# Top-k attention: head sums from the found values, one power for deviations and sums, 32-row scores, a repeated bias product

## The chip, the core and the metric

The kernel runs on one core of a Trainium2 chip. A core has five engines with a queue of instructions each, which meet only at semaphores: TensorE (PE) multiplies matrices out of SBUF into PSUM, VectorE (DVE), ScalarE (ACT) and GpSimd (POOL) work on rows of 128 partitions, and SyncE (SP) issues transfers. The metric is the device time of one launch in microseconds, the median of the runs.

## The reference

The program is a decoder stack on 64 sequences of 64 tokens with 128 channels: 4096 tokens, which the kernel holds as 32 tiles of 128 tokens (two sequences each). The change lies in the second attention. Its part that matters here is

```python
scores = jnp.einsum('bthd,bghd->bhtg', Q, K) / np.sqrt(DH)      # 4 heads of 32, 64 context rows
topv, topi = jax.lax.top_k(scores, K_TOP)                       # K_TOP = 32
probs = jax.nn.softmax(topv, axis=-1)
attn = jnp.zeros_like(scores).at[bi, hi, ti, topi].set(probs)
attn_mean = attn.mean(axis=1)
c_t = jnp.einsum('btg,bgd->btd', attn_mean, V) * text_mask[..., None]
x = layernorm(x_text, g_norm_in, b_norm_in)
scale_in, shift_in = jnp.split(c_t @ W_film_in + b_film_in, 2, axis=-1)
x = x * (1.0 + mod_gate * scale_in) + mod_gate * shift_in
```

so for each token and head the 32 largest of 64 scores are found, their softmax is spread back to its places, the heads are averaged, and the context that results gives a scale and a shift ("film") for the normalised token. A state-space convolution over the modulated tokens follows.

## The kernel before

`attention_ssm` runs over the 32 tiles, and each engine has its own loop, written out in the order in which it shall work; a step of a loop works on several tiles at once. There is no planner: the order of calls in `dve_step`, `act_step`, `pe_step` and `pool_step` is the order on the engines.

For tile t VectorE finds the 32 largest of each head in four rounds of `max` (8 values) and `match_replace` (these 8 become TAKEN), L1703 and L1709. Then it multiplies the exponentials with "is TAKEN" (L1744, here called the selection), sums each head over 64 columns (`head_sums`, L1750) and takes the reciprocal (L1752). The 8 values of each round go to `m8`.

ScalarE copies results out of PSUM and does the exponentials. In step t it copies the scores of tile t+1 (L1859) and the values of t (L1868), multiplies the reciprocals with the text mask (L1848), scales the selected exponentials of t-1 by them (L1851, four heads), copies the turned tile t+2 (L1873) and its keys (L1831: four products with a column that is one for a head's 32 channels and else zero, so that `kbd` holds the keys once for each head), copies the turned weights of t-1 (L1892), takes the exponentials of t (L1879), and copies the context of t-1 (L1896), the query of t+2 (L1837), the normalised tile t+3 (L1843) and the film of t-1 (L1902, L1903).

TensorE computes scores (L1967, against `kbd`: 128 rows, 256 columns), values (L2004), the turn of the normalised tile (L1949), keys (L1954), the film's bias (L1988, a row of ones against the bias row), the sum of the four turned heads' weights (L1975), the context (L1983), the query (L1959) and the film product (L1992), which adds to the bias in the same PSUM bank.

GpSimd negates the largest score (L1559), adds the mask to the scores of tile t+1 (L1564, which VectorE waits for), normalises tile t+3 twice (L1541, L1543), copies the context rows of t+2 (L1524), takes the reciprocal deviations of t+4 by an addition and a power (L1530, L1532: 128x2), and modulates tile t-1 (L1551, L1554). In steps 0 to 12 it also issues `pool_pair`: two indirect gathers of the routed sublayer before (L1015), which VectorE adds to x ahead of a tile's first round in tiles 2 to 14 (`dve_pair`).

VectorE loops over two tiles at a time from tile 16 to 27, ScalarE and TensorE from 2 to 27; GpSimd's steps are all written out. Behind the stage VectorE has work for a later sublayer (`k.perturb`, L2277 to L2299) ahead of its copies of the convolution (L1770); GpSimd has 8 and 4 large additions (L1613, L1617); the convolution (L2059) starts when the last tile is modulated.

## Time and profile before

| | us |
|---|---|
| median of 3 runs | 1443.75 (1441.04 to 1445.06) |
| the profiled execution's own time | 1442.74 |
| its span, first to last instruction | 1441.0 |
| busy: PE, DVE, ACT, POOL | 1302.8, 1073.8, 900.9, 692.7 |
| mean granted TensorE clock | 0.967 of full speed |
| the stage that changes: first `max` to last modulation | 463.23 to 693.49 |

Busy time is an average over stages with different limits. What the change is worth is read in the stage itself: who waits for whom there, how far apart two tiles are, and what stands on the way from one tile to the next. Times in the rows below are microseconds from the start of the span; where a row has several instructions (xN), its length is from the first start to the last end.

### The profile page before, as it was taken

To read this page: it belongs to the slowest core of one execution; us is meant where nothing else is said; L and a number is where in the kernel's file an instruction comes from. 1 tells how busy PE (TensorE), PEld (TensorE's weight loads), DVE (VectorE), ACT (ScalarE), POOL (GpSimd) and SP (SyncE) were. 2 spreads that over 40 slices of the span, in tenths; PEclk is the share of its full clock that TensorE was granted. 3 is DMA by queue.
4 is the path that set the end of the run, shared out by engine and by line. 5 is a ranking of instruction groups with operands and counts; after the bars stand their busy time and mean duration, and the time that the engine had idled before them with its cause. 6 is when DMAs were issued, how large, how long until landed. Compare 5 with 4: busy or idle time off the path is not lost.

```text
span 1441.0 us, 48806 instructions
## 1 busy us (share of the span) xinstructions
PE 1302.8 (90%) x17517; PEld 1002.8 (70%) x17517; DVE 1073.8 (75%) x4453; ACT 900.9 (63%) x1997; POOL 692.7 (48%) x1233
## 2 busy tenths in 40 slices
PE   6999999999866888888788899989999999999997
PEld 5788888888645444444555667677777777788885
DVE  5887888887452999999989544358899998766664
ACT  5666666566435877887133455545888898756553
POOL 3655555567463988664576221123334333433330
PEclk9999999999878999999999999989999999999999
DMA  8050000000443002600200100000000000000000
GB/s 197 3 131 0 0 0 1 3 26 15 127 148 112 20 19 70 132 0 1 68 4 1 39 0 0 0 1 2 3 1 0 1 3 3 2 10 7 7 16 23
DMA packets 67151, 43.14 MB, mean 30 GB/s; under 512 B 24746, under 2 KB 63492, under 8 KB 66884
## 3 DMA queue, kind: packets, MB, share of 16 engines
q1 hardware_dynamic: 58628, 33.97, 9.5%
q0 software_dynamic: 2048, 4.20, 0.9%
q10 hardware_dynamic: 6336, 3.15, 0.7%
q8 instruction: 84, 1.38, 0.4%
q14 instruction: 55, 0.45, 0.1%
HBM read 28.71 MB, written 12.58 MB: 29 GB/s over the span
## 4 chain that ended last, share of the span: by engine, by line
PE 36%; DVE 21%; ACT 7%; issue 6%; POOL 1%; SPq 1%; DMA 1%; DVEq 0%; ACTq 0%; POOLq 0%
DVE arena L1709 5%; PE ps L2332 4%; PE ps L2680 4%; DVE arena L1703 4%; PE ps L2323 4%; PE ps L2687 3%; PE ps L2761 3%; PE ps L2674 2%; PE ps L2741 2%; PE ps L2730 2%; PE ps L2749 2%; PE ps L2833 2%; DVE xn L682 1%; PE ps L2802 1%; ACT arena L2904 1%
## 5 line engine op out<-in xcount | busy, mean ns | idle before, releaser
L3193 POOL TENSOR_TENSOR arena<-arena 128x512 f32<-128x512 f32 x64 | 67.8, 1060 | 110.9 <-DVE arena L3115 110.9
L1709 DVE MATCH_REPLACE8 arena<-arena 128x64 f32<-128x64 f32 x512 | 101.8, 209 | 0.5 <-issue 0.2
L2185 DVE TENSOR_SCALAR_CACHE_REDUCE thr_hits<-thr_abs,thr_candidate 128x512 bf16<-128x512 f32 (+1 forms) x248 | 101.7, 475 | 0.0
L2680 PE MATMUL ps<-arena,toeplitz 96*128 96x128 f32 x512 | 72.2, 285 | 8.8 <-ACT arena L2914 6.0
L2332 PEld LDWEIGHTS ps<-arena,toeplitz 128*128 128x128 f32 x512 | 63.4, 192 | 21.8 <-issue 12.2
L1703 DVE MAX8 arena<-arena 128x8 f32<-128x64 f32 x512 | 76.1, 212 | 2.7 <-issue 1.9
L2405 ACT ACTIVATE toeplitz<-ps,arena 128x512 f32<-128x512 f32 x64 | 42.3, 685 | 56.8 <-PE ps L2323 56.7
L620 POOL TENSOR_TENSOR arena<-arena 128x1024 f32<-128x1024 f32 x32 | 61.4, 1919 | 31.0 <-DVE arena L561 31.0
L542 DVE TENSOR_REDUCE arena<-ps 128x16 f32<-128x1024 f32 x32 | 39.1, 1222 | 49.3 <-PE ps L361 49.2
L2680 PEld LDWEIGHTS ps<-arena,toeplitz 96*128 96x128 f32 x512 | 63.9, 196 | 14.4 <-issue 8.4
L390 PEld LDWEIGHTS ps<-arena 128*64 128x64 f32 x1024 | 60.3, 139 | 19.2 <-issue 11.0
L3167 POOL TENSOR_TENSOR ln_veps<-ln_mv,eps 128x1 f32<-128x1 f32 x64 | 12.2, 190 | 127.9 <-DVE ln_mv L2953 127.9
L2674 PE MATMUL ps<-xnT,toeplitz 128*128 128x128 f32 x512 | 69.8, 280 | 1.2 <-ACT xnT L2848 1.2
L2761 PE MATMUL ps<-arena 128*64 128x128 f32 x1024 | 67.8, 273 | 3.1 <-ACT arena L2860 3.1
L2687 PE MATMUL ps<-toeplitz,arena 96*64 96x256 f32 x512 | 70.3, 396 | 0.0
L2761 PEld LDWEIGHTS ps<-arena 128*64 128x64 f32 x1024 | 59.9, 136 | 14.8 <-ACT arena L2860 7.0
L2332 PE MATMUL ps<-arena,toeplitz 128*128 128x128 f32 x512 | 67.6, 277 | 1.0 <-ACT toeplitz L2405 1.0
L3089 DVE TENSOR_REDUCE arena<-ps 128x8 f32<-128x512 f32 x64 | 43.8, 685 | 32.8 <-PE ps L2749 32.6
L674 POOL TENSOR_TENSOR ln_veps<-ln_mv,eps 128x4 f32<-128x4 f32 x24 | 5.3, 220 | 128.0 <-DVE ln_mv L668 128.0
L341 PE MATMUL ps<-arena 96*128 96x128 f32 x512 | 65.2, 281 | 0.0
L390 PE MATMUL ps<-arena 128*64 128x128 f32 x1024 | 64.1, 277 | 1.2 <-ACT arena L461 1.2
L2674 PEld LDWEIGHTS ps<-xnT,toeplitz 128*128 128x128 f32 x512 | 63.8, 196 | 1.7 <-ACT xnT L2848 1.5
(472 smaller groups left out, 4108.0 us busy)
## 6 DMA issues: line engine op xcount, KB each, us to landing
toeplitz<-ssm_toeplitz_scratch SPq DMA_DIRECT2D x2, 2048.0 KB, 17.7
arena<-L_ffn_packed SPq DMA_DIRECT2D x24, 128.5 KB, 3.3
toeplitz<-L_ffn_packed SPq DMA_DIRECT2D x24, 128.5 KB, 2.2
f_rows<-arena SPq DMA_DIRECT2D x2, 1536.0 KB, 9.5
f_outs<-arena ACTq DMA_DIRECT2D x12, 256.0 KB, 2.5
ssm_toeplitz_scratch<-ssm_padded_kernel SPq DMA_DIRECT2D x1, 2048.0 KB, 11.5
out<-x_res SPq DMA_DIRECT2D x8, 256.0 KB, 2.3
arena<-ctx SPq DMA_DIRECT2D x2, 768.0 KB, 6.0
```

The costliest lines, as they stand in the source:

```text
L341: last = nc.tensor.matmul(ps[:, c // 4, c % 4 * P:(c % 4 + 1) * P], w_k[0:DC, c * P:(c + 1) * P], cg[0:DC, s, :], start=True, stop=True)
L390: last = nc.tensor.matmul(ps[64 * b:64 * b + 64, 2, 0:D], OT[:, b, c, :], w_o[:, b, c, :], start=(c == 0), stop=(c == C - 1))
L620: nc.gpsimd.tensor_tensor(PR_heads, PR_heads, rc.unsqueeze(2).to_broadcast([P, HEADS, CTX]), ALU.mult).then_inc(s_prob.sem, 1)
L1703: ins = V.max(m8[:, r, h, :], src[:, s, h, :])
L1709: ins = V.match_replace(W2[:, s, h, :], m8[:, r, h, :], src[:, s, h, :], TAKEN)
L2185: ins = V.tensor_scalar(self.hits[:, j, at:at + n], self.abs[:, at:at + n], self.cand[:, c:c + 1].bitcast(F32), 0.0, ALU.is_ge, ALU.add, a ...
L2332: last = nc.tensor.matmul(ps[:, 3 + x % 2, j * P:(j + 1) * P], hT[:, u % 3, j * P:(j + 1) * P], w2[:, x, c, :], start=(c == 0 and j == 0), ...
L2674: last = T_.matmul(ps[:, 1, c * P:(c + 1) * P], weights[phase].q[:, c * P:(c + 1) * P], xnT[:, s * P:(s + 1) * P], start=True, stop=True)
L2680: last = T_.matmul(ps[:, 0, c * P:(c + 1) * P], weights[phase].k[0:DC, c * P:(c + 1) * P], cg[0:DC, s, :], start=True, stop=True)
L2687: last = T_.matmul(ps[64 * m:64 * m + 64, 5, 256 * b:256 * b + 256], cg[0:DC, s, b * CTX:(b + 1) * CTX], by_parity[0:DC, m, :, :], start=T ...
L2761: last = T_.matmul(ps[64 * m:64 * m + 64, 0, 0:D], OT[:, m, c, :], w_o[:, m, c, :], start=(c == 0), stop=(c == C - 1))
L3193: G_.tensor_tensor(probs, probs, rc[:, s, :].unsqueeze(2).to_broadcast([P, heads, CTX]), ALU.mult).then_inc(s_prob.sem, 1)
```

## The change

The sums no longer come from the selected exponentials. `m8` holds the 32 found values of each head of two tiles; ScalarE takes their exponentials in place, with the accumulator giving the sum (`act_sums`, four instructions of 32 columns), at the head of its next step. The sums land beside the two variances of tile t+3 in `raw`, and GpSimd raises all six columns to -0.5 or -1 in one `pow` (`inverses`), then multiplies the four reciprocals with the text mask (`mask_inverse`), which ScalarE did. ScalarE's scaling waits for that. The first maxima of a tile wait until the sums of the tile two before have been read from `m8`.

The scores are eight products of 32 rows and 64 columns into columns 384 to 447 of PSUM banks 0 to 3, so that the keys are one copy (`kT`); since these banks also hold the turned tile, the query and the keys, their copies are waited for. The normalised tile is written to `U` directly, and ScalarE's copy goes. The film product and its copies come one step later, at the head of the step; TensorE's loop is written out. The bias product is issued twice, the first time for nothing that is kept. On GpSimd the norms and the pair stand ahead of the mask addition, and the modulation comes one step later.

```diff
-    kbd = cv.f32(2, 2, H, CTX)
+    kT = cv.f32(2, P)
     W = cv.f32(2, H, CTX)
     W2 = cv.f32(2, H, CTX)
     EX = cv.f32(2, H, CTX)
-    m8 = cv.f32(4, H, 8)
-    nm, sums, rec = cv.f32(2, H), cv.f32(2, H), cv.f32(2, H)
+    m8 = cv.f32(2, H, 4, 8)
+    nm, rec = cv.f32(2, H), cv.f32(2, H)
+    powers, raw, inv = cv.f32(2 + H), cv.f32(2, 2 + H), cv.f32(2, 2 + H)
...
-    def rstd(e, t, s):
-
-        two, rs = k.veps[:, 0, 2 * s:2 * s + 2], k.rstd[:, 0, 2 * s:2 * s + 2]
+    def add_eps(e, t, s):
+
         e.wait_ge(ln_mv_done.sem, ln_mv_done.at(t + 1))
-        nc.gpsimd.tensor_tensor(two, k.mv[:, 0, s, 1:2].to_broadcast([P, 2]), k.eps2[:], ALU.add).then_inc(ln_ve_done.sem, 1)
+        nc.gpsimd.tensor_tensor(raw[:, s, 0:2], k.mv[:, 0, s, 1:2].to_broadcast([P, 2]), k.eps2[:], ALU.add).then_inc(ln_ve_done.sem, 1)
+
+    def first_rstd(e, t, s):
+
+        add_eps(e, t, s)
         e.wait_ge(ln_ve_done.sem, ln_ve_done.at(t + 1))
-        nc.gpsimd.tensor_tensor(rs, two, k.half[:, 0:2], ALU.pow).then_inc(ln_rstd_done.sem, 1)
+        nc.gpsimd.tensor_tensor(inv[:, s, 0:2], raw[:, s, 0:2], powers[:, 0:2], ALU.pow).then_inc(inv_done.sem, 1)
+
+    def inverses(e, t, s):
+
+        e.wait_ge(ln_ve_done.sem, ln_ve_done.at(t + 4))
+        e.wait_ge(sum_done.sem, sum_done.at(t))
+        nc.gpsimd.tensor_tensor(inv[:, s, :], raw[:, s, :], powers, ALU.pow).then_inc(inv_done.sem, 1)
+        mask_inverse(e, t - 1, s)
+
+    def last_inverses(e, t, s):
+
+        e.wait_ge(sum_done.sem, sum_done.at(t))
+        nc.gpsimd.tensor_tensor(inv[:, s, 2:], raw[:, s, 2:], powers[:, 2:], ALU.pow).then_inc(inv_done.sem, 1)
+        mask_inverse(e, t - 1, s)
+
+    def mask_inverse(e, t, s):
+        e.wait_ge(inv_done.sem, inv_done.at(t + 5))
+        nc.gpsimd.tensor_scalar(rec[:, s, :], inv[:, s, 2:], tmask[:, t:t + 1], None, ALU.mult).then_inc(r_done.sem, 1)
 
     def norm(e, t, s):
 
-        e.wait_ge(ln_rstd_done.sem, ln_rstd_done.at(t + 1))
-        if not (isinstance(t, int) and t < 2):
-            e.wait_ge(xt_full.sem, xt_full.at(t - 1))
-            e.wait_ge(u_kept.sem, u_kept.at(t - 1))
-        e.nop(nofuse=True)
-        nc.gpsimd.tensor_scalar(k.xn[:, s, 0, :], k.x[:, t, :], k.mv[:, 0, s, 0:1], k.rstd[:, 0, 2 * s:2 * s + 1],
+        e.wait_ge(inv_done.sem, inv_done.at(t + 1))
+        nc.gpsimd.tensor_scalar(U[:, t, :], k.x[:, t, :], k.mv[:, 0, s, 0:1], inv[:, s, 0:1],
                                 ALU.subtract, ALU.mult).then_inc(ln_out_done.sem, 1)
-        nc.gpsimd.tensor_scalar(XS[:, t, :], k.x[:, t, :], k.mv[:, 0, s, 0:1], k.rstd[:, 0, 2 * s + 1:2 * s + 2],
+        nc.gpsimd.tensor_scalar(XS[:, t, :], k.x[:, t, :], k.mv[:, 0, s, 0:1], inv[:, s, 1:2],
                                 ALU.subtract, ALU.mult).then_inc(b_out.sem, 1)
 
...
 
         o = 1 - s
         negate_max(e, t, s)
+        if t > 0 and more(t, 3):
+            add_eps(e, t + 3, o)
+            inverses(e, t, o)
+        elif t > 0:
+            last_inverses(e, t, o)
+        else:
+            first_rstd(e, 3, 1)
+        if more(t, 3):
+            norm(e, t + 3, o)
+        if t < route.PAIRS:
+            route.pool_pair(e, t)
         if more(t, 1):
             mask_scores(e, t + 1, o)
-        if more(t, 3):
-            norm(e, t + 3, o)
         if more(t, 2):
             e.wait_ge(v_full.sem, v_full.at(t + 1))
-            e.nop(nofuse=True)
             ctx_copy(t + 2, s)
-        if isinstance(t, int) and t < route.PAIRS:
-            route.pool_pair(e, t)
-        if more(t, 4):
-            rstd(e, t + 4, s)
-        if not (isinstance(t, int) and t == 0):
-            modulate(e, t - 1, o)
+        if t > 1:
+            modulate(e, t - 2, s)
...
+            if r == 0 and half == 0 and not (isinstance(t, int) and t < 2):
+                e.wait_ge(sum_done.sem, sum_done.at(t - 1))
+                e.nop(nofuse=True)
             for h in (2 * half, 2 * half + 1):
-                ins = V.max(m8[:, r, h, :], src[:, s, h, :])
+                ins = V.max(m8[:, s, h, r, :], src[:, s, h, :])
...
-        head_sums(e, t, s)
-
-    def head_sums(e, t, s):
-        V = nc.vector
-        e.wait_ge(sel_done.sem, sel_done.at(t + 1))
-        V.tensor_reduce(sums[:, s, :], EX[:, s, :, :], AX.X, ALU.add).then_inc(n_step.sem, 1)
-        e.wait_ge(n_step.sem, n_step.at(2 * t + 1))
-        V.reciprocal(rec[:, s, :], sums[:, s, :]).then_inc(n_step.sem, 1)
...
 
         e.wait_ge(k_full.sem, k_full.at(t + 1))
-        for h in range(H):
-            last = nc.scalar.activation(kbd[:, s, :, h, :], ps[:, 2, 0:P].rearrange("p (b j) -> p b j", b=2), ACT.Copy,
-                                        scale=head_of[:, h:h + 1])
-        last.then_inc(k_laid.sem, 1)
+        nc.scalar.copy(kT[:, s, :], ps[:, 2, 0:P]).then_inc(k_laid.sem, 1)
...
+    def act_sums(e, t, s):
+
+        e.wait_ge(tk.sem, tk.at(16 * t + 16))
+        if not (isinstance(t, int) and t < 2):
+            e.wait_ge(inv_done.sem, inv_done.at(t + 3))
+        for h in range(H):
+            found = m8[:, s, h, :, :].rearrange("p r n -> p (r n)")
+            last = nc.scalar.activation(found, found, ACT.Exp,
+                                        bias=nm[:, s, h:h + 1], scale=SCALE, accum_out=raw[:, s, 2 + h:3 + h])
+        last.then_inc(sum_done.sem, 1)
+
+    def act_scale(e, t, s):
+
+        e.wait_ge(r_done.sem, r_done.at(t + 1))
+        e.wait_ge(sel_done.sem, sel_done.at(t + 1))
...
     def act_step(e, t, s):
 
         o = 1 - s
-        film = not (isinstance(t, int) and t == 0)
+        chosen = not (isinstance(t, int) and t == 0)
+        if chosen:
+            act_sums(e, t - 1, o)
+        if more(t, 2):
+            e.wait_ge(xt_full.sem, xt_full.at(t + 3))
+            nc.scalar.copy(k.xnT[:, s, 0:P], ps[:, 0, 0:P]).then_inc(xt_laid.sem, 1)
+            act_keys(e, t + 2, s)
+        if not (isinstance(t, int) and t < 2):
+            act_film(e, t - 2, s)
         if more(t, 1):
             act_scores(e, t + 1, o)
         e.wait_ge(v_full.sem, v_full.at(t + 1))
         nc.scalar.copy(vs[0:CTX, s, :, :].rearrange("p b d -> p (b d)"), ps[0:CTX, 4, 0:2 * D]).then_inc(v_laid.sem, 1)
-        if film:
+        if chosen:
             act_scale(e, t - 1, o)
         if more(t, 2):
-            e.wait_ge(xt_full.sem, xt_full.at(t + 3))
-            nc.scalar.copy(k.xnT[:, s, 0:P], ps[:, 0, 0:P]).then_inc(xt_laid.sem, 1)
-            act_keys(e, t + 2, s)
-        if film:
-            act_turned(e, t - 1, o)
+            act_query(e, t + 2, s)
         e.wait_ge(nm_done.sem, nm_done.at(t + 1))
         for h in range(H):
             last = nc.scalar.activation(EX[:, s, h, :], W[:, s, h, :], ACT.Exp, bias=nm[:, s, h:h + 1], scale=SCALE)
         last.then_inc(e_done.sem, 1)
-        if film:
+        if chosen:
+            act_turned(e, t - 1, o)
+        if chosen:
             act_context(e, t - 1, o)
-        if more(t, 2):
-            act_query(e, t + 2, s)
-        if more(t, 3):
-            act_keep_u(e, t + 3, o)
-        if film:
-            act_film(e, t - 1, o)
...
     def pe_query(e, t, s):
         e.wait_ge(xt_laid.sem, xt_laid.at(t + 1))
         e.wait_ge(q_laid.sem, q_laid.at(t))
+        if not (isinstance(t, int) and t < 2):
+            e.wait_ge(s_laid.sem, s_laid.at(t))
+            e.nop(nofuse=True)
         T.matmul(ps[:, 1, 0:P], wq, k.xnT[:, s, 0:P], start=True, stop=True).then_inc(q_full.sem, 1)
 
     def pe_scores(e, t, s):
         e.wait_ge(q_laid.sem, q_laid.at(t + 1))
         e.wait_ge(k_laid.sem, k_laid.at(t + 1))
         e.wait_ge(s_laid.sem, s_laid.at(t))
+        if more(t, 1):
+            e.wait_ge(xt_laid.sem, xt_laid.at(t + 2))
+            e.wait_ge(k_laid.sem, k_laid.at(t + 2))
         e.nop(nofuse=True)
         for b in range(2):
-            last = T.matmul(ps[64 * b:64 * b + 64, 3, 0:H * CTX], qT[:, s, 64 * b:64 * b + 64], flat(kbd[:, s, b, :, :]), start=True, stop=True)
+            toks = slice(64 * b, 64 * b + 64)
+            for h in range(H):
+                rows = slice(DH * h, DH * h + DH)
+                last = T.matmul(ps[toks, h, SC:SC + CTX], qT[rows, s, toks], kT[rows, s, toks], start=True, stop=True)
...
     def pe_film_bias(e, t):
         e.wait_ge(f_laid.sem, f_laid.at(t))
+        for n in range(1):
+            T.matmul(ps[:, 7, :], first_row, wfraw, start=True, stop=True)
         T.matmul(ps[:, 7, :], first_row, wfraw, start=True, stop=False)
...
     def pe_step(e, t, s):
 
         o = 1 - s
-        film = not (isinstance(t, int) and t == 0)
+        chosen = not (isinstance(t, int) and t == 0)
+        if more(t, 2):
+            pe_turn(e, t + 2, s)
+            pe_keys(e, t + 2, s)
+        if not (isinstance(t, int) and t < 2):
+            pe_film(e, t - 2, s)
         if more(t, 1):
             pe_scores(e, t + 1, o)
...
-            pe_turn(e, t + 2, s)
-            pe_keys(e, t + 2, s)
-        if film:
+            pe_query(e, t + 2, s)
+        if chosen:
             pe_film_bias(e, t - 1)
             pe_attn(e, t - 1, o)
             pe_context(e, t - 1, o)
-        if more(t, 2):
-            pe_query(e, t + 2, s)
-        if film:
-            pe_film(e, t - 1, o)
```

What this moves on GpSimd, in a step that has a pair. Before (L1559 is the negation of the maxima, L1564 the mask addition, L1541 and L1543 the norms, L1524 the context copy, L1015 the pair, L1530 and L1532 the addition and the power, L1551 and L1554 the modulation):

```order
L1559 TENSOR_SCALAR arena<-arena 128x4
L1564 TENSOR_TENSOR arena<-arena 128x256
L1541 TENSOR_SCALAR xn<-x_res,ln_mv,ln_rstd 128x128
L1543 TENSOR_SCALAR arena<-x_res,ln_mv,ln_rstd 128x128
L1524 COPY arena<-ctxT 128x128
L1015 DMA arena<-f_outs,arena 128x128 x2
L1530 TENSOR_TENSOR ln_veps<-ln_mv,eps_of_two_norms 128x2
L1532 TENSOR_TENSOR ln_rstd<-ln_veps,minus_half 128x2
L1551 TENSOR_TENSOR arena<-arena 128x128
L1554 TENSOR_TENSOR arena<-arena 128x128
```

After (L1574 the negation, L1528 the addition, L1540 the power, L1551 the text mask, L1556 and L1558 the norms, L1579 the mask addition, L1523 the context copy, L1566 and L1569 the modulation):

```order
L1574 TENSOR_SCALAR arena<-arena 128x4
L1528 TENSOR_TENSOR arena<-ln_mv,eps_of_two_norms 128x2
L1540 TENSOR_TENSOR arena<-arena 128x6
L1551 TENSOR_SCALAR arena<-arena 128x4
L1556 TENSOR_SCALAR arena<-x_res,ln_mv,arena 128x128
L1558 TENSOR_SCALAR arena<-x_res,ln_mv,arena 128x128
L1015 DMA arena<-f_outs,arena 128x128 x2
L1579 TENSOR_TENSOR arena<-arena 128x256
L1523 COPY arena<-ctxT 128x128
L1566 TENSOR_TENSOR arena<-arena 128x128
L1569 TENSOR_TENSOR arena<-arena 128x128
```

The mask addition, second in the step before, is eighth now, behind the power, the norms and the pair; the power has six columns, and one 128x4 instruction is new.

On TensorE, one step in the middle of the stage. Before (L1967 scores, L2004 values, L1949 turn, L1954 keys, L1988 bias, L1975 turned weights, L1983 context, L1959 query, L1992 film):

```order
L1967 MATMUL ps<-arena 64x256 x2
L2004 MATMUL ps<-arena 64x128 x2
L1949 MATMUL ps<-ident,xn 128x128
L1954 MATMUL ps<-ctxT,arena 128x128
L1988 MATMUL ps<-arena,ssm_cross_product 128x512
L1975 MATMUL ps<-ident,arena 64x128 x4
L1983 MATMUL ps<-arena 128x64 x2
L1959 MATMUL ps<-xnT,arena 128x128
L1992 MATMUL ps<-arena 128x512
```

After (L1967 turn, L1972 keys, L2021 film, L1994 scores, L2038 values, L1980 query, L2016 and L2017 bias, L2002 turned weights, L2010 context):

```order
L1967 MATMUL ps<-ident,arena 128x128
L1972 MATMUL ps<-ctxT,arena 128x128
L2021 MATMUL ps<-arena 128x512
L1994 MATMUL ps<-arena 64x64 x8
L2038 MATMUL ps<-arena 64x128 x2
L1980 MATMUL ps<-xnT,arena 128x128
L2016 MATMUL ps<-arena,ssm_cross_product 128x512
L2017 MATMUL ps<-arena,ssm_cross_product 128x512
L2002 MATMUL ps<-ident,arena 64x128 x4
L2010 MATMUL ps<-arena 128x64 x2
```

The film product has moved from the end of a step to the head of the next, the query from behind the context to ahead of the bias, and between the query and the turned weights there are two products of 512 columns where there was one.

## Rows read from the trace of the kernel before

**Rows 1.** Stretches: length, busy PE PEld DVE ACT POOL, clock, DMA share, GB/s.
```profile
463.00:570.00 107.00, 84.92 (x421) 48.32 (x419) 103.64 (x820) 84.43 (x320) 94.14 (x158) 0.95 0.10 27
570.00:684.00 114.00, 97.41 (x478) 54.73 (x477) 108.83 (x891) 91.80 (x358) 67.64 (x136) 0.96 0.24 51
```

**Rows 2.** Order of time, VectorE: start, length; selections of tiles 1, 14, 31.
```profile
475.44 0.43 DVE L1744 SCALAR_TENSOR_TENSOR arena<-arena 128x256 f32<-128x256 f32 x1
...
569.21 0.43 DVE L1744 SCALAR_TENSOR_TENSOR arena<-arena 128x256 f32<-128x256 f32 x1
...
624.47 0.42 DVE L1750 TENSOR_REDUCE arena<-arena 128x4 f32<-128x256 f32 x1
...
625.09 0.61 DVE L1703 MAX8 arena<-arena 128x8 f32<-128x64 f32 x4
...
684.38 0.42 DVE L1744 SCALAR_TENSOR_TENSOR arena<-arena 128x256 f32<-128x256 f32 x1
```

**Rows 3.** Order of time, GpSimd, one step with a pair.
```profile
477.97 0.25 POOL L1559 TENSOR_SCALAR arena<-arena 128x4 f32<-128x4 f32 x1
...
478.90 0.80 POOL L1541 TENSOR_SCALAR xn<-x_res,ln_mv,ln_rstd 128x128 f32<-128x128 f32 x1
...
480.90 1.09 POOL L1015 DMA_INDIRECT arena<-f_outs,arena  x1 [0.18 <-issue]
...
483.27 0.22 POOL L1530 TENSOR_TENSOR ln_veps<-ln_mv,eps_of_two_norms 128x2 f32<-128x2 f32 x1
483.57 0.72 POOL L1532 TENSOR_TENSOR ln_rstd<-ln_veps,minus_half 128x2 f32<-128x2 f32 x1
484.28 0.45 POOL L1551 TENSOR_TENSOR arena<-arena 128x128 f32<-128x128 f32 x1
...
485.30 0.24 POOL L1559 TENSOR_SCALAR arena<-arena 128x4 f32<-128x4 f32 x1
```

**Rows 4.** Groups of instructions, GpSimd: powers of 2 and 4 columns.
```profile
L676 POOL TENSOR_TENSOR ln_rstd<-ln_veps,minus_half 128x4 f32<-128x4 f32 x24 | 24.8, 1032 | 1.9
...
L1532 POOL TENSOR_TENSOR ln_rstd<-ln_veps,minus_half 128x2 f32<-128x2 f32 x32 | 23.2, 724 | 2.5
```

**Rows 5.** Order of time, TensorE, a tile of the second part.
```profile
625.57 1.02 PE L1988 MATMUL ps<-arena,ssm_cross_product 128*128 128x512 f32 x2
627.00 1.09 PE L1975 MATMUL ps<-ident,arena 128*64 128x128 f32 x8 [0.41 <-ACT arena L1851]
628.48 0.63 PE L1983 MATMUL ps<-arena 64*128 64x64 f32 x4 [0.40 <-issue]
629.04 0.49 PE L1959 MATMUL ps<-xnT,arena 128*128 128x128 f32 x2
```

**Rows 6.** Order of time, TensorE, first attention: 64-row products.
```profile
209.67 1.16 PE L361 MATMUL ps<-arena 64*64 64x64 f32 x64
```

**Rows 7.** Order of time, ScalarE, the tile of rows 5.
```profile
625.01 0.37 ACT L1859 COPY arena<-ps 128x256 f32<-128x256 f32 x1
...
625.88 1.06 ACT L1851 ACTIVATE arena<-arena 128x64 f32<-128x64 f32 x4
...
628.12 0.26 ACT L1892 COPY arena<-ps 64x128 f32<-64x128 f32 x1
```

**Rows 8.** Line view, VectorE's readout: ns least, median, most.
```profile
L2185 DVE DVE_READ_ACCUMULATOR thr_hits<-thr_abs,thr_candidate x248: 76/81/88, 28.1 to 367.1; 128x1 f32 x124
```

**Rows 9.** Groups of instructions, ScalarE: its smallest.
```profile
L1924 ACT ACTIVATE table_preload<-minus_half 128x1 f32<-128x1 f32 x1 | 0.2, 203 | 0.0
```

**Rows 10.** Order of time, TensorE and VectorE, behind the stage.
```profile
690.85 1.88 PE L2046 MATMUL ps<-arena,ident 128*128 128x512 f32 x4
...
693.59 15.13 PE L2059 MATMUL ps<-arena,toeplitz 64*64 64x32 f32 x512 [0.86 <-issue]
...
697.44 1.12 DVE L2277 TENSOR_SCALAR arena<-thr_abs,thr_found 128x4 f32<-128x4 f32 x1
...
712.91 4.27 DVE L1770 COPY arena<-ps 128x512 f32<-128x512 f32 x7
```

55 lines of the change are left out of this document (25 added, 30 removed).

## The prediction

> **What bounds the kernel now.** I read the share of each engine by stretch first, since the change touches only the top-k attention, which lies between 463 and 694 us of the span. VectorE is busy 103.64 of 107 us up to 570 and 108.83 of 114 us after that; GpSimd is at 94.14 of 107 in the first stretch and at 67.64 of 114 in the second [rows 1]. So the stage has two parts with different neighbours: in the first, GpSimd also gathers two tiles of the sublayer before in each step (the pairs), and VectorE adds them; in the second it does not. Then I read VectorE in order of time, by the one selection that each tile has: 475.44 (tile 1), 569.21 (tile 14) and 684.38 (tile 31) [rows 2]. That is 93.77 us for 13 tiles, 7.21 each, with pairs, and 115.17 us for 17 tiles, 6.77 each, without. VectorE sets the pace in both, but the queues behind it are close. One whole GpSimd step of the first part, from one negation of the maxima to the next, takes 485.30 - 477.97 = 7.33 us with no gap longer than that of an issue [rows 3]: GpSimd is as full as VectorE, and gets through the part only by falling behind a little. The third queue is a loop between ScalarE and TensorE, which the reader finds by following one tile: the scaled weights (625.88) let TensorE turn them (627.00), a copy (628.12) lets the context product start (628.48), and so on into the film product [rows 5, 7].
>
> **The change part by part.**
>
> VectorE loses the sum over 64 values and the reciprocal: 625.09 - 624.47 = 0.62 us a tile [rows 2]. Its new wait, of a tile's first maxima for the sums of the tile two before, has a whole tile of slack and costs nothing as long as ScalarE is less than a tile late; all of VectorE's tile is queued behind it. If VectorE went on setting the pace, 31 tiles would give 19 us. It does not, by the two sums that follow.
>
> GpSimd, first part. Of the 7.33 us of a step, the power of two columns holds 0.71, from 483.57 to 484.28 [rows 3]. After the change it is a power of six columns, and behind it stands the multiplication by the text mask, 128x4 like the negation, for which I take 0.22 of that one's 0.25 [rows 3]; all else in the step is issued as before in another order. The power is the unknown. With 2 columns it takes 724 ns, with 4 it takes 1032 [rows 4], so 154 ns a column, and 6 columns come to 1.34. Bounds: 0.72, if the two new pairs of columns were free, and three times 0.724 = 2.17. I take 1.34, since both rows lie on that line's lower end. The multiplication has to wait for its end, some 0.10, as the power now waits for the addition ahead of it (483.27 + 0.22 to 483.57 [rows 3]). The step: 7.33 - 0.71 + 1.34 + 0.10 + 0.22 = 8.28 us, against 7.33. The mask addition, which lets VectorE start the next tile, now stands behind the power, the norms and the pair, so GpSimd's step is handed to VectorE in full: a tile costs 8.28 in place of 7.21. Steps 2 to 12 are such steps (0 and 1 lack the modulation, step 0 the wide power): 11 x 1.07 = **+11.8 us**. What was hidden before by letting GpSimd fall behind has no cover any more.
>
> ScalarE and TensorE, second part. ScalarE loses three of four key products, the copy of the normalised tile and the small multiplication, and gets four exponentials of 32 columns with a sum. Now 4 exponentials or scalings of 64 columns take 1.06 [rows 7], 0.265 or less each; for 32 columns I take 0.22. The readout of the sum is shown on VectorE alone, where it is an instruction of 81 ns; ScalarE's smallest instruction takes 203 ns [rows 8, 9]. Bounds 0 and 0.20 each; I take 0.08. Sums: 4 x 0.30 = 1.20. The order is what matters. TensorE's queue in a step is now turn, keys, film (two tiles back), scores, values, query, both bias products, turning of the weights, context. The scores wait for the key copy of the tile ahead, which stands behind the sums on ScalarE; the sums stand behind the copy of the context; the context stands behind both bias products. That closes a loop inside one step. With a hand-over of 0.08 between engines (between the copy's end at 628.12 + 0.26 and 628.48 lie 0.10, between 625.88 + 1.06 and 627.00 lie 0.06 [rows 5, 7]):
> - context's end to its copy, and on to the next instruction: 0.25
> - sums 1.20, the copies of the turned tile and of the keys 0.42 (one such copy is 0.26 [rows 7], and they overlap), hand-over 0.08
> - scores: 8 products, 16 halves, at 1.16 us for 64 halves [rows 6] 0.29, end of the last 0.15, hand-over, copy 0.37 [rows 7], hand-over: 0.97
> - query 0.40 of its 0.49 [rows 5]
> - two bias products: one takes 1.02 [rows 5], two of that shape 1.88 [rows 10], so one more costs 0.86, and the two hold the queue for 1.72
> - turning 1.09 [rows 5], hand-overs and copy 0.42 [rows 7], context 0.63 [rows 5]
>
> Sum 7.18 us. That is the pace of the second part, since VectorE would need 6.77 - 0.62 = 6.15, and GpSimd without the pair (480.90 to 483.27 and the 0.18 ahead of it [rows 3]) 8.28 - 2.55 = 5.73. Bounds: 6.85 with a free readout (then the film product stands in TensorE's way instead), 7.66 with 0.20. 17 x (7.18 - 6.77) = **+7.0 us**. In the first part the same loop lies under GpSimd's 8.28.
>
> The 32-row scores weigh little in the loop, 0.29, by the 64-row form. The Trainium skill (TensorEngine Tiling (Array Packing), Key Properties) says that a change of the tiling mode drains TensorE. The trace has such changes in each tile already, and the 64-row context product starts 0.10 us after the copy that it waits for [rows 5, 7], so I see no drain to price; if each of the two new changes a tile cost the 0.15 with which the last product ends, the 17 tiles would add 5 us by that rule.
>
> The end of the stage. The last tile's chain gets sums, a 4-column power and the multiplication in place of the reduction and the reciprocal, about +0.9, and both bias products now stand between the context and the film product, about +1.4; and the sums of the last tile start late, as ScalarE is behind VectorE by then, up to 2. I take **+4 us** (bounds 2 and 6).
>
> What gives some back. The convolution starts when that chain ends (693.59) and ends at 708.72, but its results are copied by VectorE only from 712.91 to 717.18 [rows 10], since VectorE has other work in between which GpSimd's additions after the stage stretch (a 128x4 operation takes 1.12 us there [rows 10]). After the change VectorE ends its last tile some 17 us later and the convolution some 23 later, so VectorE has about 5 us more ahead of those additions, in which such operations are short. The copies then end soon after the convolution: at best one copy, 0.61, behind it, 7.8 us less than the 8.46 now; at worst slowed by GpSimd, 6 less. I take **-7 us**.
>
> Sum: 11.8 + 7.0 + 4 - 7 = +15.8 on the profiled execution's 1442.74 us (span 1441.0), which is 1.0 below the median of the runs shown: 1458.5, so **1458 us**. Everything ahead of the stage and behind the copies moves unchanged; the four small fills less in the preparation lie beside TensorE's work and cost or give nothing.
>
> **The rivals.**
> - The wide power is cheap: 0.72 as two columns. The first part then has 7.66 a tile, 11 x 0.62 = 6.8 less: 1451. For it: a fixed part of some 0.42 us in both rows; against it: the straight rise from 2 to 4.
> - The readout costs a whole instruction, or TensorE falls to its lower level inside the loop. At 7.66 a tile the second part costs 8 more: 1466. For it: in the loop every delay counts, and the readout is nowhere shown on ScalarE.
> - The second part runs at VectorE's pace. The place is the queue ahead of the turning: if the second bias product lay wholly in a wait that is there anyway, and the sums were as short as plain copies, the loop would fall below 6.15, and from there VectorE decides. Then 17 x (6.15 - 6.77) = -10.5 in place of +7.0, the end +2 in place of +4: 11.8 - 10.5 + 2 - 7 = -3.7, 1439. For it: TensorE still waits 0.41 ahead of the turning now [rows 5]; against it: 1.03 would have to go from the sum of 7.18, and the wait is only 0.41.
> - The change frees VectorE and nothing else moves: GpSimd's mask addition is late only by what VectorE got free, and the time stays at 1443. Against it: 8.28 is a sum of GpSimd's own work, not of waits.
>
> **How the numbers follow.** My sum as it stands 0.57, cheap power 0.11, dear readout or lower clock 0.16, VectorE's pace 0.08, no change 0.08. The range goes from the cheap power with a free readout (1451 - 5.6, about 1446) to the dear readout with a power somewhat above the line (1466 + 5): 1446 to 1471. A measurement of this kernel tells 0.3%, 4.3 us, from no change. Faster by more than that needs the third rival a bit beyond its price: 0.06. Within it: no change, the rest of the third, and a little of the cheap power, 0.12. Slower: 0.82.
>
> **What would show it.** In the profile after: VectorE's selections 8.2 to 8.3 us apart while there are pairs, with idle time that ends on GpSimd's mask addition; the power of 6 columns at about 1.34; about 7.2 apart after that, with VectorE waiting and TensorE going from the query through two bias products into the turning without a wait; copies of the convolution right behind its end. It would be wrong if selections stood 6.2 apart in the second part, if the power took 0.8 or 2, or if a sum took 0.25 or 0.5 a head.

## The result and the profile after

The changed kernel takes 1469.38 us (median of 4 runs, 1465.79 to 1470.86) against 1444.41 for the kernel before (1441.04 to 1445.27): 1.0174 times as long, 95% interval 1.0147 to 1.0201. Its profiled execution has 1467.89 us with a span of 1466.2, that of before 1442.74 with 1441.0: the 25.2 us between the two spans are what has to be found.

First the same two stretches as in [rows 1], the columns as there.

```profile
470.00:580.00 110.00, 84.56 (x558) 48.07 (x558) 86.86 (x702) 72.03 (x327) 97.56 (x156) 0.95 0.06 17
580.00:700.00 120.00, 97.42 (x673) 55.80 (x673) 96.86 (x811) 87.81 (x396) 83.81 (x157) 1.00 0.27 58
```

VectorE was busy 97% and 95% of the two stretches before and is at 79% and 81% now. In the first GpSimd is the fullest engine; in the second no engine is full, though TensorE and VectorE are busy for four fifths of it. The order of time on VectorE answers [rows 2], by the selections of tiles 1, 14, 28 and 31:

```profile
478.65 0.43 DVE L1765 SCALAR_TENSOR_TENSOR arena<-arena 128x256 f32<-128x256 f32 x1
...
585.58 0.45 DVE L1765 SCALAR_TENSOR_TENSOR arena<-arena 128x256 f32<-128x256 f32 x1 [0.19 <-ACT arena L1898]
...
693.50 0.46 DVE L1765 SCALAR_TENSOR_TENSOR arena<-arena 128x256 f32<-128x256 f32 x1 [1.63 <-ACT arena L1898]
...
714.30 0.42 DVE L1765 SCALAR_TENSOR_TENSOR arena<-arena 128x256 f32<-128x256 f32 x1 [0.81 <-ACT arena L1898]
```

Tiles 1 to 14 take 106.93 us in place of 93.77. Tiles 14 to 28 take 107.92, 7.71 each, and the last three 20.80; before these were 95.36 (6.81 each) and 19.81. VectorE now waits, in the second part for ScalarE's exponentials (L1898), which are late themselves.

In the first part the order of time on GpSimd answers [rows 3]: one step, from one negation (L1574) to the next.

```profile
523.79 0.23 POOL L1574 TENSOR_SCALAR arena<-arena 128x4 f32<-128x4 f32 x1
...
524.27 1.36 POOL L1540 TENSOR_TENSOR arena<-arena 128x6 f32<-128x6 f32 x1
525.74 0.31 POOL L1551 TENSOR_SCALAR arena<-arena 128x4 f32<-128x4 f32 x1
...
527.79 1.10 POOL L1015 DMA_INDIRECT arena<-f_outs,arena  x1 [0.17 <-issue]
...
530.27 0.73 POOL L1579 TENSOR_TENSOR arena<-arena 128x256 f32<-128x256 f32 x1
...
532.13 0.24 POOL L1574 TENSOR_SCALAR arena<-arena 128x4 f32<-128x4 f32 x1
```

That is 8.34 us without a wait for another engine; the mask addition (L1579) is near its end. The power of six columns is 1.36. The list of waits from 487 to 570 us (total, times, longest) shows VectorE's maxima waiting for that addition:

```profile
DVE arena L1724 <- POOL arena L1579: 13.4, 8, 1.8
```

In the second part one turn of the loop between ScalarE and TensorE reads like this (all engines, order of time), from one context product (L2010) to the next; it answers [rows 5, 7].

```profile
640.58 0.63 PE L2010 MATMUL ps<-arena 64*128 64x64 f32 x4 [0.40 <-issue]
...
641.24 0.27 ACT L1911 COPY arena<-ps 128x128 f32<-128x128 f32 x1 [0.76 <-PE ps L2010]
...
641.65 0.32 ACT L1856 ACTIVATE arena<-arena 128x32 f32<-128x32 f32 x1
641.88 0.19 ACT L1856 ACTIVATION_READ_ACCUMULATOR arena<-arena 128x1 f32 x1
641.98 0.31 ACT L1856 ACTIVATE arena<-arena 128x32 f32<-128x32 f32 x1
...
643.03 0.26 ACT L1843 COPY arena<-ps 128x128 f32<-128x128 f32 x1
...
643.69 0.38 PE L1994 MATMUL ps<-arena 32*64 32x64 f32 x16 [1.01 <-ACT arena L1843]
...
644.33 0.37 ACT L1874 COPY arena<-ps 128x256 f32<-128x256 f32 x1 [0.49 <-PE ps L1994]
...
644.95 0.46 PE L1980 MATMUL ps<-xnT,arena 128*128 128x128 f32 x2 [0.30 <-ACT arena L1874]
...
645.25 1.02 PE L2016 MATMUL ps<-arena,ssm_cross_product 128*128 128x512 f32 x2
...
646.11 1.02 PE L2017 MATMUL ps<-arena,ssm_cross_product 128*128 128x512 f32 x2
...
647.06 1.09 PE L2002 MATMUL ps<-ident,arena 128*64 128x128 f32 x8
...
648.19 0.26 ACT L1907 COPY arena<-ps 64x128 f32<-64x128 f32 x1 [1.00 <-PE ps L2002]
...
648.55 0.63 PE L2010 MATMUL ps<-arena 64*128 64x64 f32 x4 [0.40 <-issue]
```

The four sums overlap, and so do the products that stand next to each other in TensorE's queue; everywhere else a row starts only when the one above has ended, with a gap. Four gaps are larger than counted: 0.41 from the start of the context's copy to the first sum (0.16 in the next tile), 0.40 from the key copy's end to the scores (0.25 in the next tile), 0.64 from the start of the scores to their copy, 0.25 from that copy's end to the query.

Behind the stage ([rows 10] before) the chain that ended last shows:

```profile
730.08 15.14 PE ps L2090 x512
745.24 0.70 DVE arena L1783
```

The convolution starts at 730.08, 15.8 us behind the last selection (9.2 before), and its last copy lies right behind its end. The account of the 25.2 us, by the same events in both traces:

| stretch | before | after | difference |
|---|---|---|---|
| up to the stage's first maxima | 463.23 | 465.64 | +2.4 |
| to the selection of tile 1 | 12.21 | 13.01 | +0.8 |
| tiles 1 to 14 | 93.77 | 106.93 | +13.2 |
| tiles 14 to 31 | 115.17 | 128.72 | +13.5 |
| last selection to convolution | 9.21 | 15.78 | +6.6 |
| convolution to the first row of the residual pass | 28.61 | 20.86 | -7.8 |
| from there to the end of the span | 718.8 | 715.3 | -3.5 |

The first and the last line lie in unchanged code. Both vary as much among the profiled executions of this document, which share that code: the first maxima start between 463.1 and 470.2 us, and the last stretch takes 714.9 to 718.8. In the last the granted clock goes with it: in the following sublayer 40 us that begin at 954 us have 0.92 before, and the same 40 us, which begin at 983 now, have 1.00.

### The profile page after: what moved, and what is told of

Read it like the earlier page. It is cut to its first block, busy times and chain, and to the rows that moved or that the text cites. A ratio compares the mean times of both kernels' runs of the same rounds, so it can differ in the third digit from the quotient of the medians.

```text
span 1466.2 us, 49546 instructions
## 1 busy us (share of the span) xinstructions
PE 1316.6 (90%) x17965; PEld 1011.2 (69%) x17965; DVE 1050.2 (72%) x4386; ACT 897.0 (61%) x2093; POOL 721.2 (49%) x1269
## 4 chain that ended last, share of the span: by engine, by line
PE 42%; ACT 8%; DVE 8%; POOL 7%; issue 6%; SPq 1%; DMA 1%; ACTq 0%; DVEq 0%; POOLq 0%
PE ps L2363 4%; PE ps L2711 4%; PE ps L2354 4%; PE ps L2718 3%; PE ps L2792 3%; PE ps L2705 2%; PE ps L2772 2%; PE ps L2761 2%; PE ps L2780 2%; POOL arena L1015 2%; PE ps L2864 2%; PE ps L2002 1%; PE ps L2016 1%; PE ps L2017 1%; DVE xn L682 1%
## 5 line engine op out<-in xcount | busy, mean ns | idle before, releaser
L370 PE MATMUL ps<-arena 96*64 96x512 f32 x256 | 64.0, 612 | 0.7 <-issue 0.5
```

The lines of the kernel that those rows point to most:

```text
L370: last = nc.tensor.matmul(ps[64 * m:64 * m + 64, 6 + b, :], cg[0:DC, s, 64 * b:64 * b + 64], w_v_heads[0:DC, m, :, :], start=True, stop=True)
```

## The experiments

The pace of a part is read in each profile as above, from the selections of tiles 1, 14 and 28. Where nothing else is said the kernel is the changed one with the edit shown; a ratio is always to the kernel before, run beside it.

### The second bias product: in the changed kernel, and alone

```
     def pe_film_bias(e, t):
         e.wait_ge(f_laid.sem, f_laid.at(t))
-        for n in range(1):
-            T.matmul(ps[:, 7, :], first_row, wfraw, start=True, stop=True)
         T.matmul(ps[:, 7, :], first_row, wfraw, start=True, stop=False)
```

> The changed kernel with one film bias product again in place of two. Theory (the ScalarE-TensorE loop sets the second part, 7.71 us a tile as measured): the second product holds TensorE's queue 0.86 us between query and turning, so the selections of the second part come to 6.85 apart; 16 tiles give 13.8 us and the end 0.9: about 1455. The first part stays at 8.3, which is GpSimd's. Rival (clock): without the filler TensorE's granted clock falls below 1.00 in the second part, its products lengthen and the pace stays over 7.4: 1464 to 1469. Rival (cover): the second product lies in a wait, and nothing changes: 1469.

Measured: 1454.81 us (1451.61 to 1456.32), 1.0072 of before, interval 1.0044 to 1.0100. The second part goes at 6.89 (selections at 582.62 and 679.10 for tiles 14 and 28), the first at 8.18. The loop theory holds, to 0.04 a tile. The stretch from 590 to 680 us has a granted clock of 1.00 with one product as with two, so the second product buys nothing there. More than half of what the change costs is this one product.

The same two lines added to the kernel before:

> The kernel before with the second film bias product alone. Theory (VectorE sets the pace there, and the turning waits 0.41 us behind one bias product): of 0.86 us a tile 0.4 lies in that wait, the other 0.45 delays ScalarE's part of the loop, which has slack against VectorE's 6.77: 0 to 2 us, 1444 to 1447. Rival (the loop has no slack): 17 to 30 times 0.45, 1452 to 1458. Rival (clock): the second part's granted clock rises from 0.96 to 1.00 and the time falls by some us: 1440.

Measured: 1443.61 us against 1443.83, ratio 1.0006, interval 0.9983 to 1.0028; pace 7.24 and 6.81 against 7.21 and 6.81 without it. The clock rival does not hold either: from 590 to 680 us the granted clock is 1.00 here and 0.94 in the trace of before, and the pace is the same. (The kernel before with one wait more, further down, has a single product and 1.00 there too, so the second product need not be what raised it.) The product is free where VectorE sets the pace, and costs 0.82 us a tile where the queue that holds it is part of the loop that does.

### The terms of the loop, one by one

Without the two empty instructions:

```
         if not (isinstance(t, int) and t < 2):
             e.wait_ge(s_laid.sem, s_laid.at(t))
-            e.nop(nofuse=True)
         T.matmul(ps[:, 1, 0:P], wq, k.xnT[:, s, 0:P], ...
...
             e.wait_ge(k_laid.sem, k_laid.at(t + 2))
-        e.nop(nofuse=True)
         for b in range(2):
```

> The changed kernel without the two empty instructions of TensorE behind the waits of the scores and of the query. Theory (late hand-overs): after the key copy's end 0.25 to 0.40 us pass until the scores, after the score copy's end 0.25 until the query, where 0.08 to 0.10 was counted; if the empty instruction makes that, both fall to 0.10 and the second part goes from 7.71 to about 7.35: 6 us less, 1463. Rival: the time lies in the waits themselves (five in a row ahead of the scores), and nothing changes: 1469.

Measured: 1462.63 us, ratio 1.0129 (1.0091 to 1.0166); second part 7.46. The order of time on ScalarE and TensorE:

```profile
646.58 0.26 ACT L1843 COPY arena<-ps 128x128 f32<-128x128 f32 x1
...
646.99 0.37 PE L1992 MATMUL ps<-arena 32*64 32x64 f32 x16 [0.50 <-ACT arena L1843]
...
647.60 0.37 ACT L1874 COPY arena<-ps 128x256 f32<-128x256 f32 x1 [0.21 <-DVE arena L1724]
...
648.12 0.46 PE L1979 MATMUL ps<-xnT,arena 128*128 128x128 f32 x2 [0.18 <-ACT arena L1874]
```

Both hand-overs are 0.15 now (646.84 to 646.99, 647.97 to 648.12), where they were 0.25 to 0.40 ahead of the scores and 0.25 ahead of the query. So the empty instruction was 0.10 to 0.25 of the one and 0.10 of the other. It is not as dear everywhere: the context product has one too, in the kernel before as well, and starts 0.10 behind its copy (648.19 + 0.26 to 648.55). What tells the places apart, the number of waits ahead perhaps, was not tried. The copy of the scores still starts 0.61 behind their start.

ScalarE's tiles written out in place of the loop over pairs of tiles:

```
-        pipelined_tiles(e, lambda t, s: act_step(e, t, s), tail=4)
+        for t in range(TILES):
+            act_step(e, t, t % 2)
```

> The changed kernel with ScalarE's tiles written out, nothing else. Theory (ScalarE's loop edge costs 0.25 us in every second tile of the second part, between the copy of the context and the sums): the selections come 7.55 to 7.6 apart in every tile, 7.71 to 7.58 on average, 1.7 us less: 1467 to 1468. Rival (the 0.25 is the wait for VectorE's last maxima, not the loop): the alternation stays, 1469.

Measured: 1464.82 us, ratio 1.0136 (1.0114 to 1.0158); second part 7.44, twice the gain expected.

```profile
628.90 0.27 ACT L1911 COPY arena<-ps 128x128 f32<-128x128 f32 x1 [0.76 <-PE ps L2011]
629.07 0.33 ACT L1856 ACTIVATE arena<-arena 128x32 f32<-128x32 f32 x1
...
630.96 0.38 PE L1995 MATMUL ps<-arena 32*64 32x64 f32 x16 [0.60 <-ACT arena L1843]
...
631.42 0.37 ACT L1874 COPY arena<-ps 128x256 f32<-128x256 f32 x1 [0.17 <-PE ps L1995]
```

The gap ahead of the sums is 0.17 in every tile: that was the loop's edge. What was not expected: the copy of the scores follows their start by 0.46 in place of 0.64. That copy has three waits ahead of it, and inside the loop their values come from registers. Whether it is the registers or the way in which the loop's instructions are brought in was not tried.

Without the summing output. This kernel leaves out the head sums: the places of the sums are filled with ones once, ahead of the stage, and the weights are scaled by a constant. So only its time is read, not its result.

```
-                                        bias=nm[:, s, h:h + 1], scale=SCALE, accum_out=raw[:, s, 2 + h:3 + h])
+                                        bias=nm[:, s, h:h + 1], scale=SCALE)
```

> The changed kernel without the summing output of ScalarE's 32-column exponentials, so it leaves out the head sums: the weights are scaled by a constant. Theory (a sum costs 0.306 us a head from start to start, of which 0.09 is the readout): four of them take 0.34 off the loop, the second part goes from 7.71 to about 7.37 and the time to 1464. Rival (the readout counts with its whole 0.19 us): 0.76 a tile, pace 6.95, 1457. Rival (the sums are not on the loop): pace 7.7, 1469. The first part stays at 8.3 in all three.

Measured: 1462.27 us, ratio 1.0115 (1.0092 to 1.0137); second part 7.34. The readout is an instruction of 0.19 us, but it overlaps the next exponential, and four of them cost 0.37 a tile, 0.09 each. The prediction's 0.08 stands; its rival of a dear readout does not.

### The loop shortened in three places at once

The edits are those of the first three diffs above, in one kernel: one bias product, no empty instructions, ScalarE's tiles written out.

> The changed kernel with one bias product, without the two empty instructions, and with ScalarE's tiles all written out in place of a loop over pairs of tiles. Theory (the terms of the loop add up): 6.89 as measured with one bias product, less 0.25 and less 0.12 for half a loop edge: 6.5 a tile in the second part, below the 6.8 of the kernel before; the first part stays at 8.2 to 8.3 by GpSimd; 1448. Rival (another chain is next, from the sums over GpSimd's wide power to the scaling and the turning): the pace stays at 6.7 or above, 1451.

Measured: 1453.35 us, ratio 1.0055 (1.0030 to 1.0080); second part 6.78, first 8.18. The rival was right in the pace. The three edits give 1.5 us more than one bias product alone, by the medians (the intervals overlap) and by the pace, which is 6.78 in place of 6.89 where the theory wanted 6.5; another chain is next. In the order of time:

```profile
640.10 0.31 ACT L1856 ACTIVATE arena<-arena 128x32 f32<-128x32 f32 x1
...
640.65 1.35 POOL L1540 TENSOR_TENSOR arena<-arena 128x6 f32<-128x6 f32 x1 [0.78 <-ACT arena L1856]
...
642.10 0.30 POOL L1551 TENSOR_SCALAR arena<-arena 128x4 f32<-128x4 f32 x1
...
642.52 1.06 ACT L1866 ACTIVATE arena<-arena 128x64 f32<-128x64 f32 x4 [0.20 <-POOL arena L1551]
...
643.63 1.09 PE L2001 MATMUL ps<-ident,arena 128*64 128x128 f32 x8 [0.37 <-ACT arena L1866]
...
645.94 0.33 ACT L1856 ACTIVATE arena<-arena 128x32 f32<-128x32 f32 x1
```

The sums release the wide power, this the mask product, this the scaling, this the turning, and the context behind it the next sums (639.17 and 645.94, 6.77 apart, as the selections). GpSimd's power is on this second loop with 1.45 us.

### The first part: what GpSimd's power holds up

The power on two columns, and reciprocals and mask product on VectorE:

```
-        nc.gpsimd.tensor_tensor(inv[:, s, :], raw[:, s, :], powers, ALU.pow).then_inc(inv_done.sem, 1)
-        mask_inverse(e, t - 1, s)
+        nc.gpsimd.tensor_tensor(inv[:, s, 0:2], raw[:, s, 0:2], powers[:, 0:2], ALU.pow).then_inc(inv_done.sem, 1)
...
         topk_round(e, t, s, 2)
+        if not (isinstance(t, int) and t == 0):
+            reciprocals(e, t - 1, o)
```

> The changed kernel with the power on 2 columns as before; the reciprocals of the sums and the product with the text mask go to VectorE behind the third round, two 128x4 instructions a tile. Theory (the first part is GpSimd's own work, 8.34 us a step without a gap): it loses 0.64 of the power and 0.41 of the multiplication, to 7.3, and then the loop's 7.7 decides in the first part too: 12 x 0.6 = 7 us less, 1462; the second part stays at 7.7. Rival (the ScalarE-TensorE loop already sets both parts): nothing in the first part, 1469. Rival (what VectorE gets back costs): the second part rises above 7.7.

Measured: 1470.17 us, ratio 1.0194 (1.0147 to 1.0241); first part 8.04 in place of 8.23, second 7.69. The first part moved by a third of what the theory wanted, and the time not at all: what was gained went again behind the convolution, from whose start to the residual pass 26.4 us pass here in place of 20.9, as GpSimd's additions meet VectorE's perturbed weights again. In the first part GpSimd's step had room now, but behind the third round the reciprocals come late. In the list of waits from 485 to 565 us (total, times, longest) ScalarE's scaling waits for VectorE's mask product (L1726), in each of ten tiles:

```profile
ACT arena L1862 <- DVE arena L1726: 12.5, 10, 1.5
```

So the edit was made again, with the reciprocals behind the second round and with the three edits that shorten the loop:

```
         topk_round(e, t, s, 1)
+        if not (isinstance(t, int) and t == 0):
+            reciprocals(e, t - 1, o)
         topk_round(e, t, s, 2)
```

> The same three edits, and with them the power on 2 columns and reciprocals and mask product on VectorE, now behind the second round in place of the third, so that ScalarE's scaling does not wait for them. Theory (GpSimd's own step of 7.3 us sets the first part once the loop is short): 13 tiles at 7.3 are 12 us less than with the wide power; the second part at VectorE's own 6.6; 1438. Rival (the first part hangs on the loop, and the wide power on GpSimd was cover): the first part stays near 8, 1447.

Measured: 1449.15 us, ratio 1.0021 (1.0003 to 1.0038); first part 7.66, second 6.65. The second part is as expected and faster than before's 6.81. The first part lies between the theories. The kernel of the section above differs from this one in nothing but the power and the reciprocals, and had 8.18: so GpSimd's wide power and mask product did hold the first part up, by 0.52 a tile. The time is nevertheless above both that were expected, as the stage's end keeps its longer chain (13.9 us from the last selection to the convolution, 9.2 before) and only 3.2 of the 7.8 us behind it come back (25.4 to the residual pass). In the first part VectorE is full again (busy 74.80 of 76.60 us from 487 to 563.6) although it has 0.62 less and 0.4 more to do than before. Its groups of instructions in the first part (count, busy, mean ns), of this kernel and then of before:

```profile
L1202 DVE SCALAR_TENSOR_TENSOR x_res<-arena,x_res 128x128 f32<-128x128 f32 x20 | 10.8, 576 | 0.0
L1760 DVE SCALAR_TENSOR_TENSOR arena<-arena 128x256 f32<-128x256 f32 x10 | 5.8, 578 | 1.1
```

```profile
L1202 DVE SCALAR_TENSOR_TENSOR x_res<-arena,x_res 128x128 f32<-128x128 f32 x20 | 6.1, 347 | 0.0
...
L1744 DVE SCALAR_TENSOR_TENSOR arena<-arena 128x256 f32<-128x256 f32 x11 | 4.7, 430 | 1.2
```

Two pair additions a tile (L1202) are 0.46 us longer together and the selection 0.15; without that VectorE would need 7.05. By the order of time they meet GpSimd's mask addition, which takes 0.95 on average in place of 0.72, while before and in the changed kernel the pair additions lie beside the gather and take 0.35 each. GpSimd's step is 7.67 with that, without a wait for another engine. So VectorE's relief seems to be spent again, on the reciprocals and on operations that now lie beside GpSimd's; this is read from the rows, and no run takes the two apart or shows which of the two full engines sets the 7.66.

### The end of the stage

Three products that nobody reads, ahead of the last turning:

```
         pe_film(e, TILES - 2, 0)
+        for n in range(3):
+            T.matmul(ps[:, 0, :], k.ident[:], wf, start=True, stop=True)
         pe_attn(e, TILES - 1, 1)
```

> The changed kernel with three products of 0.86 us, whose result nobody reads, where TensorE waits 3.26 us for the last tile's scaled weights. Theory (the end of the stage lasts 6.6 us longer and not 4 because the granted clock falls to 0.50 behind that wait, and turning, context and both bias products run at the lower level: 1.97 and 1.08 in place of 1.09 and 0.63, and so on): the turning takes 1.09 again, from the last selection to the convolution 13 us pass in place of 15.8, and the time is 2 to 3 us less, 1466 to 1467. Rival (the clock falls wherever the engine stood just before, whatever fills it, or the fillers are late): the turning stays at 1.9, 1469 or a little above.

Measured: 1465.60 us, ratio 1.0143 (1.0106 to 1.0181). The turning in the changed kernel, then in this one (order of time, TensorE):

```profile
720.22 1.97 PE L2002 MATMUL ps<-ident,arena 128*64 128x128 f32 x8 [3.26 <-ACT arena L1866]
...
722.58 1.08 PE L2010 MATMUL ps<-arena 64*128 64x64 f32 x4 [0.40 <-issue]
```

```profile
717.23 1.09 PE L2002 MATMUL ps<-ident,arena 128*64 128x128 f32 x8 [0.68 <-ACT arena L1866]
718.71 0.63 PE L2010 MATMUL ps<-arena 64*128 64x64 f32 x4 [0.40 <-issue]
```

In the changed kernel TensorE waits 3.26 us here, and from 722 to 726 us the granted clock is 0.50, the 1.2 GHz level; with the wait filled it is 1.00 from 716 to 720. The convolution starts 12.8 us behind the last selection in place of 15.8. These 3 us are shown in the profile. What they are worth in time is not: 2.3 of them go again behind the convolution, from whose start to the residual pass 23.2 us pass in place of 20.9, since VectorE's short operations now meet GpSimd's additions (8x128 operations that took 0.28 take 1.25). The medians differ by 3.8, with intervals that overlap, and 2.5 of the 3.1 us between the two spans lie ahead of the stage, in unchanged code.

### What was given back, and a kernel faster than both

If the collision of GpSimd's additions with VectorE's perturbed weights is what held the copies up before, it can be taken from the kernel before without the change. First by one wait:

```
+        e.wait_ge(k.perturbed.sem, k.perturbed.at(1))
         for g in range(GROUPS):
             film_and_u(g)
```

> The kernel before with one wait more: GpSimd's additions behind the stage start only when VectorE has ended its perturbed weights. Theory (what the change gave back, 7.8 us, is the collision of these two, in which a 128x4 operation of VectorE takes 1.12 to 1.20 us in place of 0.17 to 0.23): VectorE is through 11 us earlier, the copies end right behind the convolution, and the time falls by 6 to 8 us: 1437. Rival (the additions are then late for the residual pass, or collide with the copies instead): 1442 to 1446.

Measured: 1441.93 us against 1444.94, ratio 0.9982, interval 0.9959 to 1.0005. The copies do end right behind the convolution, but only half the gain is there: from its start to the residual pass 24.7 us in place of 28.6, and 20.9 in the changed kernel. The additions that were held are now in the way of the next thing, as the order of time shows (VectorE's four sums ahead of the residual pass):

```profile
717.59 1.36 DVE L1589 TENSOR_TENSOR arena<-arena 128x512 f32<-128x512 f32 x1
718.37 6.27 POOL L1617 TENSOR_TENSOR x_res<-x_res,arena 128x512 f32<-128x512 f32 x4
718.99 1.64 DVE L1592 TENSOR_TENSOR arena<-arena 128x512 f32<-128x512 f32 x1
```

These sums take 0.69 alone. So ten of the twelve additions were taken from there and put beside VectorE's maxima and replacements:

```
+    EARLY = {15: (bias_x, 0), 16: (bias_x, 1), 18: (bias_x, 2), 19: (bias_x, 3), 20: (film_and_u, 0),
+             22: (film_and_u, 1), 23: (film_and_u, 2), 24: (film_and_u, 3), 26: (film_and_u, 4), 28: (film_and_u, 5)}
...
             pool_step(e, t, t % 2)
+            if t in EARLY:
+                EARLY[t][0](e, EARLY[t][1])
```

> The kernel before with ten of GpSimd's twelve 128x512 additions taken from behind the stage into its second part, where GpSimd has room (67.64 of 114 us busy), one each in ten of the last seventeen steps; the arithmetic is the same. Theory (the additions behind the stage cost VectorE its port there, first in the perturbed weights, or, when they are held back, in the residual pass): both collisions go, the copies end 0.7 us behind the convolution and the residual pass starts about 6 us behind it in place of 13.7: 7 us less, 1437. The second part's pace of 6.8 stays if the port does not matter to the maxima and replacements. Rival (the additions slow VectorE's tile there): 0.3 to 0.6 us for each of ten, the gain shrinks to 2 us or less: 1442 to 1444.

Measured: 1438.26 us (12 runs) against 1445.04, ratio 0.9960, interval 0.9938 to 0.9983: faster than both kernels. The second part's pace is 6.83 against 6.81, so ten additions cost VectorE 0.3 us in all. Behind the stage, in order of time, two 128x4 operations of VectorE, the last copy and the residual pass:

```profile
698.60 0.23 DVE L2281 TENSOR_SCALAR arena<-thr_abs,thr_found 128x4 f32<-128x4 f32 x1
...
699.13 0.17 DVE L2283 TENSOR_TENSOR arena<-arena 128x4 f32<-128x4 f32 x1
...
709.92 0.69 DVE L1774 COPY arena<-ps 128x512 f32<-128x512 f32 x1 [2.08 <-PE ps L2063]
...
715.62 1.11 DVE L682 TENSOR_SCALAR xn<-arena,ln_mv,ln_rstd 128x128 f32<-128x128 f32 x4 [0.93 <-POOL ln_rstd L676]
```

The first of them is the operation that took 1.12 in [rows 10]; the second took 1.19 there, at 699.84. From the convolution's start (694.8) to the residual pass are 20.8 us in place of 28.6, which is the 7.8 that the change gave back.

The Trainium skill (SBUF — State Buffer, Who interferes with whom) says that a VectorE instruction with two inputs in SBUF contends with a GpSimd instruction that reads SBUF, and one with at most one such input outside the two-port modes does not. The traces agree in this: the two-input 128x4 operation takes 0.17 us without the additions and 1.19 beside them, while the mean of the maxima was 212 ns without them and 213 with them. The 128x4 operation with a single tensor input and a column of scalars (TENSOR_SCALAR) was stretched as well, from 0.23 to 1.12, so the number of inputs alone does not tell which instructions are touched; whether it ran in a two-port mode no run shows.

## Why the prediction was right and where it was wrong

The direction was right, and so was what sets the pace: GpSimd's own step in the first part, the loop between ScalarE and TensorE in the second. The sum of the sizes was short. On the profiled execution 15.8 us were forecast and 25.2 measured, so 1469 is 11 above the likeliest value, 1458. That it lies inside the range of 1446 to 1471 is in part luck: the upper end was drawn for a dear readout and a dear power, and neither came. Step by step:

- **VectorE's 0.62 and its free wait.** Right: the list of waits names the sums in 2 tiles of the first part and in none of the second, and in these two VectorE waits no longer (1.8 and 1.5 us) than in the tiles around them, where it waits for GpSimd. VectorE does not set the pace in either part.
- **First part, +11.8; measured +13.2.** The size of the step was right (8.28 said, 8.34 in the trace, and the power 1.34 against 1.36). The count was short: twelve intervals, not eleven, are of that length, which is 1.1 us; and each was 0.07 longer on average, as the multiplication took 0.31 in place of 0.22; the thirteenth interval, at 6.77, gave 0.4 back. The interval ahead of them, to tile 1, was left out with 0.8.
- **Second part, +7.0; measured +13.5.** This is the step that failed, and in size, not in mechanism. The loop exists, as taking out one product (0.82 against 0.86) and the readout (0.09 against 0.08) showed. The hand-overs were mis-sized. They were taken as 0.08 from rows of before (0.06 to 0.10), and one of those rows has an empty instruction too. The new ones cost more: by the runs, the empty instructions ahead of scores and query are 0.25 a tile, and ScalarE's tiles in a loop 0.27. Taken from the measured 7.71 both together leave 7.19, against 7.18 said; that the two add was worked out and not run, and smaller terms were off both ways (the scores took 0.38 where 0.29 and an end of 0.15 were summed, of which the 0.15 stood on no row; the two bias products held the queue 1.81 and not 1.72 in the tile shown). Over 14 tiles these 0.52 are 7.3 us; the last three tiles went at 6.93 and gave 0.7 back.
- **End of the stage, +4; measured +6.6.** Above its upper bound. The chain of sums, power, mask and two products was counted; that TensorE's granted clock stands at the lower level, 0.50, behind the wait that this chain makes was not. Filling the wait took 3.0 off this stretch.
- **Give-back, -7; measured -7.8.** Right, and the reason too: the same 7.8 came from moving GpSimd's additions alone. It hangs on when the stage ends: where edits brought the end forward, 2.3 to 5.6 us of it went again.
- **The rivals.** The dear readout or lower clock named the measured time, 1466, but not by what happened: the readout was as cheap as taken, and the clock inside the loop is 1.00. VectorE's pace, the cheap power and no change all fell.
- **The rule weighed.** The Trainium skill's drain at a change of the tiling mode (TensorEngine Tiling (Array Packing), Key Properties) would have added 5 us, at the 0.15 that the prediction assumed for each of two changes a tile. With the late hand-overs taken out, the loop has 0.01 left over the sum where 0.30 would be needed, so nothing here points to such a price; no run takes a change of mode out by itself.

## What to carry to other kernels

Work taken off a full engine pays only down to the pace of the next queue, so add up the loops through the other engines before moving it, and count each hand-over as it will be issued (number of waits, empty instructions, inside a loop or written out), not as the nearest row has it. A filler is free in a queue that waits and costs its whole length in one that is part of the pacing loop. Two-input work of GpSimd belongs beside maxima and replacements of VectorE, not beside its two-input or TENSOR_SCALAR operations. And read a gain at the end of the program too: 3 us won at the end of a stage were mostly lost in the next collision.
